# Message stage: the g rows added to the x rows by accumulating gathers

**Profile.** How to read it: one execution, slowest core, us unless ns; L and a number is a source line. 1 busy time by engine, 2 the same in 40 slices (tenths; PEclk the granted TensorE clock), 3 DMA queues, 4 the chain that set the end, 5 groups by cost and what they waited for, 6 DMA issues and landing times. The chain is left out here.

```text
span 2923.1 us, 38324 instructions
## 1 busy us (share of the span) xinstructions
PE 1546.9 (53%) x7126; PEld 1263.0 (43%) x7126; DVE 2059.1 (70%) x5884; ACT 1766.9 (60%) x7184; POOL 1630.3 (56%) x1411
## 2 busy tenths in 40 slices
PE   0395777777778600000016666666666655666663
PEld 0384656665666500000005544545555444555553
DVE  5483666656666699977728888888888885666665
ACT  0395667766677500566637777777777765655564
POOL 0006788878878561000038777777777713666666
PEclk9998556656656555555556766666666766666556
DMA  4105666666566300233345655555555522222221
GB/s 116 75 0 136 168 166 169 168 166 168 161 174 167 105 0 0 87 128 128 127 146 129 160 147 148 156 146 149 152 145 145 155 70 79 72 77 75 74 72 53
DMA packets 184882, 347.47 MB, mean 119 GB/s; under 512 B 67839, under 2 KB 75485, under 8 KB 184101
## 3 DMA queue, kind: packets, MB, share of 16 engines
q1 hardware_dynamic: 90614, 231.93, 22.3%
q0 software_dynamic: 94112, 114.11, 19.5%
HBM read 167.73 MB, written 128.18 MB: 101 GB/s over the span
## 5 line engine op out<-in xcount | busy, mean ns | idle before, releaser
L899 POOL DMA_INDIRECT arena<-in_x,idx x400 | 550.9, 1377 | 154.3 <-issue 105.3
L540 DVE BATCH_NORM_STATS2 norm_st<-arena 128x6 f32<-128x256 f32 (+1 forms) x1084 | 387.3, 417 | 329.3 <-DMA arena<-in_x 322.3
L610 ACT ACTIVATE arena<-arena,norm_nb,norm_r 128x128 f32<-128x128 f32 (+1 forms) x990 | 401.6, 481 | 227.0 <-DVE norm_nb L584 226.9
L671 PE MATMUL bank<-ident,arena 128*128 128x128 f32 (+1 forms) x1184 | 262.7, 396 | 442.4 <-ACT arena L577 366.6
L701 PE MATMUL bank<-w_ut,arena 128*128 128x129 f32 (+1 forms) x1968 | 455.3, 367 | 0.0
L834 POOL DMA_DIRECT2D arena<-in_x x98 | 102.1, 1041 | 581.9 <-DMA arena<-c_rows 581.7
L671 PEld LDWEIGHTS bank<-ident,arena 128*128 128x128 f32 (+1 forms) x1184 | 229.1, 215 | 453.0 <-ACT arena L577 355.8
L701 PEld LDWEIGHTS bank<-w_ut,arena 128*128 128x128 f32 (+1 forms) x1968 | 351.0, 251 | 81.4 <-issue 70.4
L1292 POOL DMA_INDIRECT edge_feat<-x_rows,idx x200 | 305.9, 1530 | 61.0 <-issue 60.4
L687 ACT ACTIVATE arena<-bank 128x512 f32<-128x512 f32 (+1 forms) x296 | 168.0, 591 | 253.4 <-PE bank L671 213.8
L1292 POOL DMA_INDIRECT edge_feat<-g_rows,idx x200 | 254.5, 1273 | 93.2 <-POOL idx L1286 47.5
(11 more groups left out here) (240 smaller groups left out, 4227.6 us busy)
## 6 DMA issues: line engine op xcount, KB each, us to landing
arena<-c_rows SPq DMA_DIRECT2D x98, 512.0 KB, 4.0
arena<-in_x POOLq DMA_DIRECT2D x98, 512.0 KB, 6.7
out_rows<-arena SPq DMA_DIRECT2D x98, 512.0 KB
xs_rows<-arena SPq DMA_DIRECT2D x50, 250.0 KB
xd_rows<-arena SPq DMA_DIRECT2D x50, 250.0 KB
arena<-xd_rows SPq DMA_DIRECT2D x50, 250.0 KB
g_rows<-arena SPq DMA_DIRECT2D x50, 250.0 KB
x_rows<-arena SPq DMA_DIRECT2D x50, 250.0 KB
```

The costliest lines, as they stand in the source:

```text
L540: ins = V.bn_stats(pair.rearrange("p k s -> p (k s)"), x_of(step.back(lag))[:, t:t + 2, :].rearrange("p k f -> p f k"))
L610: ins = nc.scalar.activation(xb[:, t, :], xb[:, t, :], ACT.Identity, scale=self.r[0:p, par, at:at + 1], bias=self.nb[0:p, par, at:at + 1])
L671: ins = nc.tensor.transpose(bank[self.t_banks[g]][:, t * p:(t + 1) * p], rows[:, t, :], ident[0:p, 0:p])
L899: nc.gpsimd.indirect_dma_start(out=rows2[:, p2, k * F:(k + 1) * F], out_offset=None, in_=x, in_offset=bass.IndirectOffsetOnAxis(ap=idx2[:, ...
```

**Starting point.**

| | us |
|---|---|
| median of 3 runs | 2929.82 (2925.57 to 2930.68) |
| the profiled execution, its own time | 2924.74 |
| its span | 2923.1 |
| VectorE busy | 2059.1 (70%) |
| ScalarE busy | 1766.9 (60%) |
| GpSimd busy | 1630.3 (56%) |
| TensorE matmul busy | 1546.9 (53%) |

**Reference program.**

```
x  = layernorm(x + layer0(x, src, dst, ...))            # graph attention
# layer 1, one row per edge:
em = concat([x[src], x[dst]], -1)
em = relu(layer_norm(em @ msg_w + msg_b, msg_g, msg_beta)) * edge_weight
messages = segment_sum(em, dst) / counts
h  = relu(layer_norm(concat([x, messages]) @ upd_w + upd_b, upd_g, upd_beta))
g  = sigmoid(x @ gate_w + gate_b)
x  = layernorm(x + g * h + (1 - g) * x)
```

**Change tried.** The four g gathers write with an addition onto the loaded rows of x in place of a buffer of their own, after the four x1 gathers and after a wait for the load. VectorE's addition, its semaphore and the wait for it are gone, and so is the buffer.

```diff
--- before.py
+++ after.py
@@ -1234,7 +1234,7 @@
 
         take = carve(edge_feat)
         sbuf, run6 = take(EP, U, QT * F), take(EP, U, QT * F)
-        grow, drow = take(EP, 3, QT * F), take(EP, 3, QT * F)
+        drow = take(EP, 3, QT * F)
         z6 = take(EP, 2, QT * F)
         xt6, mt6 = ([take(128, QT * EP) for _ in range(2)] for _ in range(2))
         junk6 = take(EP, QT * F // 2).bitcast(bf16).rearrange("p (k f) -> p k f", f=F)
@@ -1245,8 +1245,8 @@
                     t_banks=(5, 5))
         ring_m = ring_g
         s_gin = [sem(f"gathered{n}") for n in range(3)]
-        s_icp6, s_u6, s_w6, s_f6, s_cy6 = (sem(n) for n in (
-            "idx6_copied", "m_u", "m_weighted", "m_summed", "carry6_ready"))
+        s_icp6, s_w6, s_f6, s_cy6 = (sem(n) for n in (
+            "idx6_copied", "m_weighted", "m_summed", "carry6_ready"))
         ring_out.resume(PART_A)
         with nc.Block() as block:
             @block.sync
@@ -1287,12 +1287,18 @@
                             .then_inc(s_icp6, 1)
                         pool.wait_ge(s_icp6, it.n + 1)
                         pool.sem_inc(s_go, 1)
-                        for k in range(2 * QT):
-                            rows, table = (grow, g_dram) if k < QT else (drow, x1_dram)
+                        for k in range(QT, 2 * QT):
                             nc.gpsimd.indirect_dma_start(
-                                out=rows[:, r3, (k % QT) * F:(k % QT + 1) * F], out_offset=None, in_=table,
+                                out=drow[:, r3, (k % QT) * F:(k % QT + 1) * F], out_offset=None, in_=x1_dram,
                                 in_offset=bass.IndirectOffsetOnAxis(ap=cols[:, k:k + 1], axis=0))\
                                 .then_inc(s_gin[r3], 16)
+                        pool.wait_ge(ring_in.of(it), ring_in.done(it))
+                        pool.sem_inc(s_go, 1)
+                        for k in range(QT):
+                            nc.gpsimd.indirect_dma_start(
+                                out=sbuf[:, it.slot, k * F:(k + 1) * F], out_offset=None, in_=g_dram,
+                                in_offset=bass.IndirectOffsetOnAxis(ap=cols[:, k:k + 1], axis=0),
+                                compute_op=ALU.add).then_inc(s_gin[r3], 16)
                     chunk = it.ahead(PART_A).back(-1)
                     if chunk.on(CHUNKS):
                         add_rows(pool, chunk)
@@ -1305,15 +1311,11 @@
                 def body(it):
                     chunk, new, old = it.ahead(PART_A), it.back(1), it.back(3)
                     if new.on(EG):
-                        dve.wait_ge(ring_in.of(new), ring_in.done(new))
                         dve.wait_ge(s_gin[new.ring(3)], 16 * 2 * QT * (new.uses(3) + 1))
-                        V.tensor_tensor(tiles(sbuf, new), tiles(sbuf, new), tiles(grow, new), ALU.add)\
-                            .then_inc(s_u6, 1)
                     if chunk.on(CHUNKS):
                         dve.wait_ge(ring_sum.of(chunk), ring_sum.done(chunk))
                         norm1.dve_stats(dve, chunk)
                     if new.on(EG):
-                        dve.wait_ge(s_u6, new.n + 1)
                         norm_s.dve_stats(dve, new)
                     if chunk.back(3).on(CHUNKS):
                         norm2.dve_shift(dve, chunk.back(3))
```

**Forecast.** It took a circle between ScalarE and TensorE to pace most of about 50 message steps of some 17 us; eight steps times 0.686 us gave about 5 us back, nothing elsewhere, hence 2925 us, range 2911 to 2946 us.

**After the run.** New time over old: 1.0203, so slower.

The changed kernel takes 2990.35 us in the median (2977.56 to 2995.32) against 2929.6 us before; the ratio is 1.0203, with a 95% interval of 1.0170 to 1.0237. It is 61 us slower, outside the range that was forecast. The profiled execution took 2991.96 us, with a span of 2990.3 us.

A forecast was written before the change was run, and what follows sets the result against it.

The forecast's parts named there:

- VectorE's addition would give nothing back in most steps: Message stage, about two steps in three: VectorE already waits for ScalarE's exponent, so removing its 0.686 us addition lengthens that wait.
- GpSimd's slack: GpSimd in the message stage: 56.8 us in 33 waits, about 1.3 us a step, available to absorb dearer gathers.
- the strongest way to a slower kernel: GpSimd's four accumulating gathers: 0.5 us more each, 1.3 us hidden, 0.7 us over 50 steps, about 2965 us; slower: 0.24.
- accumulation as such need not make issuing dearer: GpSimd's g gathers: no extra issue time assumed, because the accumulating load of x issues in 1.04 us.
- the 5 us that the addition was to give back: VectorE at six long waits and eight ScalarE waits for its statistics: eight such steps times 0.686 us come back.

**Why the prediction was wrong.**

The main cause: an indirect gather that accumulates keeps GpSimd 0.79 us longer than a plain one (1997 against 1206 ns in the median). Four of them add 3.2 us to each of 50 steps by these medians; GpSimd's own time in a step, its waits for TensorE taken off, was measured to grow by 2.8 us, from 15.8 to 18.6 us. GpSimd had about 1.2 us of slack in a step (60 us of such waits over the stage, none of them in its first 13 steps), and so it became the engine that sets the pace: its step went from 17.05 to 18.63 us, and the kernel from 2929.6 to 2990.35 us. This is shown from three sides. With plain gathers in place of the accumulating ones and a GpSimd memset of 966 ns behind each, the kernel took 2989.28 us, the same time without any accumulation. With all four accumulating and two other gathers of each step left out, it took 2932.84 us, no slower than before (ratio 1.0008, 0.9986 to 1.0030). With two of the four accumulating it took 2941.19 us, and with none 2946.07 us: two a step fitted into the slack.

- Right: that VectorE's addition would give nothing back in most steps, as VectorE waits for ScalarE there. With plain gathers and no addition VectorE waited longer for ScalarE's exponent, 61.9 us where it was 40.0 (1520 to 2300 us), and the kernel was no faster than before.
- Right: that GpSimd's slack decides, put at about 1.3 us a step, and that a dearer issue was the strongest way to a slower kernel: four times the extra issue, less the slack, in every step. The size was wrong: the extra was assumed as 0.5 us a gather and measured as 0.79, and the time as 2965 us where it was 2990.35. With 0.79 us the same sum would give about 3020 us, too much: GpSimd's own time in a step grew by 2.8 us and not by 3.2, and what follows the stage's last step took 10 us less. A slower kernel had been given a chance of 0.24.
- Wrong, and the step that failed: "accumulation as such need not make issuing dearer", which put the extra issue at nothing in the forecast. It was inferred from the accumulating load of x that issues in 1.04 us. That load is a direct one; no plain copy of the same shape stood beside it in the trace, so it told nothing of what accumulation adds to an indirect gather. Before the change no row had a price for it. The issue was therefore an unknown to be bounded, and 0.3 us more for each gather (1.2 us over four) was already enough to use up the slack. The rows did not support a forecast of a gain.
- Wrong: the 5 us that the addition was to give back, at the turns of the loop (its jump back after six steps) and where ScalarE waits for VectorE. Without the addition and without accumulation the kernel took 2946.07 us, 0.58% more than before (0.37 to 0.80%). With only the order of the gathers changed and the addition kept, it took 2927.84 us, so the order alone is not the reason. The trace of the kernel without the addition puts the loss at the turn, where VectorE stalls for 7.0 us and another 2.2 us in front of the next statistics at one turn; the kernel before has one stall of 5.9 us there. Six steps with their turn take 108.5 us and not 105.5. The missing instruction alone does not explain it: with memsets of 0.70 us behind the plain gathers and the same instructions on VectorE, it stalled for 4.1 and 1.7 us at one turn and six steps took 105.6 us. Of the wait for the load of x, which the change moved to GpSimd, GpSimd's rows show at most 0.9 us in the kernel with plain gathers. The place that g is written to changed with it and was not tried alone. Why the turn grew stays open.

The 16 us by which the kernel with plain gathers is slower than before and the 44 us that accumulation adds are differences of kernels, not two shares of one time. In the changed kernel GpSimd is the limit and VectorE's stalls lie partly inside its steps.

Of the issue, the Trainium skill says (GPSIMD Engine Reference, "When to use GPSIMD") that a pair of GpSimd's cores makes the descriptors of the DMAs issued through it, one the read and one the write side. The trace shows GpSimd busy with each issue, 1997 ns in the median for the accumulating gathers with 416 packets each and 1206 ns for the plain ones with 80. Whether the packets or their descriptors make up the 0.79 us no run here shows.

Of the turn, the Trainium skill says (Runtime: NRT & Kernel Launch, "Instruction fetch mechanics"): "Branching breaks sequential prefetch." The traces agree so far as there is a stall at each turn, 5.6 to 7.1 us on VectorE in the kernel before from the turn at 1714 us on, put down to no other engine; that it is the fetch was not shown by itself.

**What to carry to other kernels.**

When work is moved from one engine to the issue of DMAs on another, price the new form of issue, not the transfer: here GpSimd paid four times 0.79 us a step to save VectorE one 0.69 us addition. Compare that with the receiving engine's slack in a step, and look in which steps that slack lies: here two accumulating gathers in a step fitted into it and four did not, and GpSimd had no wait at all in its first 13 steps. A filler of the same length on the issuing engine tells its time from the load on the queues, but read in the trace what dose it gave: memsets of 0.70 us left the gathers 0.2 us closer together than the accumulating ones, and the kernel took 2947.72 us, hardly more than the 2946.07 us without them; memsets of 966 ns brought it to 2989.28 us.

**What the runs showed of the hardware.**

An indirect gather of 125 rows of 512 bytes takes GpSimd 1.2 us, and gathers in a row start 1.5 us apart; with an addition onto its destination in SBUF it takes 2.0 us and they start 2.3 us apart, with 416 packets in place of 80. It landed a median of 5.0 us after its issue, where a plain gather issued in its place took 4.6.

A loop on VectorE stalled 5.6 to 7.1 us at its turn, the jump back after six steps. In the kernel with plain gathers, whose steps have one VectorE instruction of 0.69 us less, it stalled 6.8 to 7.5 us and then another 1.7 to 2.2 us, and six steps with their turn took 108.5 us in place of 105.5. With the same VectorE instructions and memsets of 0.70 us on GpSimd it stalled 3.9 to 4.9 and 1.6 to 1.7 us, and six steps took 105.6 us. What sets the length of the stall no run here shows.

These memsets, four in each of 50 steps, made VectorE 20 us busier over the span (2051.6 against 2031.5 us).
